# LSTM recurrence on one core: the cell of one half of the state in PSUM, the low state of the other by a scan, one product earlier

### What is the reference?

```python
def step(carry, xw_t):                  # 256 times; xw = x @ Wx + b
    prev_h, prev_c = carry              # 8 x 256 each
    a = xw_t + prev_h @ Wh              # Wh: 256 x 1024
    i = jax.nn.sigmoid(a[:, :H])
    f = jax.nn.sigmoid(a[:, H:2 * H])
    o = jax.nn.sigmoid(a[:, 2 * H:3 * H])
    g = jnp.tanh(a[:, 3 * H:])
    next_c = f * prev_c + i * g
    next_h = o * jnp.tanh(next_c)
    return ((next_h, next_c), next_h)

x = x + _L0_cond_ref(x, cond_1024, Wx, Wh, b)      # the LSTM
ys = cond_1024 / 16
d = jax.lax.rsqrt(jnp.einsum('bi,io->bo', ys * ys, weight * weight) + EPS)
x = x + jnp.einsum('bsi,io->bso', x * ys[:, None, :], weight) * d[:, None, :]
```

### What does the change do?

The cell of half 0 moves from SBUF into a PSUM bank (`spare_ps`), while that of half 1 stays in SBUF. The forget gate is taken in two activations, one for each half, and f*c in two products. The o gate and tanh of the cell of half 1 go into every third element of one row (`state_in`), and the high state of half 1 into every third element of `H_hi1`; the low state of half 1 is then one scan over these rows, which no longer reads the full state. The full state of half 1 is made last in the step. TensorE does one product of g of half 1 (high state of half 0) earlier, ahead of its wait for the high state of half 1, and its o products of half 0 wait for the second forget activation. Ahead of the steps, products of the start state move in front of the transpose of the weights' maxima; the four products of the demodulation's norm are spread over four steps; behind the steps, the last residual, its modulation and the products go half by half, with the transposes of the residual behind the products.

```diff
-        cells = [sb(f"cells{q}", [P, KC, SLOTS * N]) for q in range(2)]
+        cells1 = [sb(f"cells1{q}", [P, SLOTS * N]) for q in range(2)]
         forget = [sb(f"forget{q}", [P, KC, N]) for q in range(2)]
-        so = [sb(f"so{q}", [P, KC, N]) for q in range(2)]
-        tc = [[sb(f"tc{q}{h}", [P, N]) for h in HALVES] for q in range(2)]
-        H_hi = [sb(f"H_hi{h}", [P, WIN, WIN, N], F16) for h in HALVES]
-        H_lo = [sb(f"H_lo{h}", [P, WIN, WIN, N], F16) for h in HALVES]
+        so0 = [sb(f"so0{q}", [P, N]) for q in range(2)]
+        tc0 = [sb(f"tc0{q}", [P, N]) for q in range(2)]
+        state_in = [sb(f"state_in{q}", [P, SLOTS * N]) for q in range(2)]
+        H_hi0 = sb("H_hi0", [P, WIN, WIN, N], F16)
+        H_lo0 = sb("H_lo0", [P, WIN, WIN, N], F16)
+        H_hi1 = sb("H_hi1", [P, WIN, WIN, N, SLOTS], F16)
+        H_lo1 = sb("H_lo1", [P, WIN, WIN, N, SLOTS], F16)
+        H_hi = [H_hi0[:], H_hi1[..., SLOTS - 1]]
+        H_lo = [H_lo0[:], H_lo1[..., SLOTS - 1]]
         ig_ps = [[pb(f"ig_ps{q}{h}", [P, 4, BT, N]) for h in HALVES] for q in range(2)]
         fo_ps = [pb(f"fo_ps{q}", [P, 4, BT, N]) for q in range(2)]
         spare_ps = pb("spare_ps", [P, 512])
+        cells = [(spare_ps[:, (3 + q) * BT * N // 2:(3 + q) * BT * N // 2 + SLOTS * N], cells1[q][:])
+                 for q in range(2)]
         side_ps = pb("side_ps", [P, 512])
         y_ps = side_ps[:, 0:D]
         xT_ps = side_ps[:, D:D + KC * P]
...
         def slot(scan, i):
             return scan[..., i:SLOTS * N:SLOTS]
+        so = [[so0[q][:], slot(state_in[q], 1)] for q in range(2)]
+        tc = [[tc0[q][:], slot(state_in[q], 2)] for q in range(2)]
         def gates_of(scan, h):
...
                 if n == 0 and s == 1:
                     act.wait_ge(w1_loaded, 16)
                     nc.scalar.activation(w1_sq[:], w1_sb[:], ACT.Square).then_inc(w1_sq_ready, 1)
+                if n == 0 and s == 2:
+                    act.wait_ge(bias_ready, 1)
+                    nc.scalar.mul(bias_scaled[:], bias_parts[:], scale_w[0:3 * QUAD, :]).then_inc(bias_scaled_ready, 1)
                 if n == 1 and s == 3:
                     act.wait_ge(demod_turned, 1)
                     nc.scalar.copy(demod[:], y_ps[:, 0:D]).then_inc(demod_ready, 1)
...
             def step(n, s):
                 t, q, r = n * BT + s, n % 2, s % 2
                 act.wait_ge(f_summed, t)
-                nc.scalar.activation(forget[r][:], fo_ps[q][:, 0:KC, s, :], ACT.Sigmoid,
-                                     scale=unscale_reg).then_inc(forget_ready, 1)
+                for h in HALVES:
+                    nc.scalar.activation(forget[r][:, h], fo_ps[q][:, h, s, :], ACT.Sigmoid,
+                                         scale=unscale_reg).then_inc(forget_ready[h], 1)
                 for h in HALVES:
                     act.wait_ge(ig_summed[h], t)
                     nc.scalar.activation(gates_of(scan_in[r], h), ig_ps[q][h][:, 0:2, s, :], ACT.Tanh,
                                          scale=unscale_reg).then_inc(ig_ready[h], 1)
                 for h in HALVES:
                     act.wait_ge(o_summed[h], t)
-                    ins = nc.scalar.activation(so[r][:, h], o_at(q, h)[:, s, :], ACT.Sigmoid, scale=unscale_reg)
+                    ins = nc.scalar.activation(so[r][h], o_at(q, h)[:, s, :], ACT.Sigmoid, scale=unscale_reg)
                     if h == 1:
                         ins.then_inc(o1_read, 1)
                     act.wait_ge(c_ready[h], t + 1)
-                    nc.scalar.activation(tc[r][h][:], slot(cells[1 - r][:, h], 2), ACT.Tanh,
+                    nc.scalar.activation(tc[r][h], slot(cells[1 - r][h], 2), ACT.Tanh,
                                          scale=0.5).then_inc(tc_ready[h], 1)
                 side(n, s)
...
             def kept(t):
                 r = t % 2
-                dve.wait_ge(forget_ready, t + 1)
-                nc.vector.tensor_tensor(slot(scan_in[r][:, :, 1], 2), forget[r][:], slot(cells[r][:], 2),
-                                        ALU.mult).then_inc(kept_ready, 1)
+                for h in HALVES:
+                    dve.wait_ge(forget_ready[h], t + 1)
+                    nc.vector.tensor_tensor(slot(scan_in[r][:, h, 1], 2), forget[r][:, h], slot(cells[r][h], 2),
+                                            ALU.mult).then_inc(kept_ready[h], 1)
             def cell(t, h):
                 r = t % 2
                 if h == 0:
-                    dve.wait_ge(kept_ready, t + 1)
-                dve.wait_ge(ig_ready[h], t + 1)
-                nc.vector.tensor_tensor_scan(cells[1 - r][:, h], scan_in[r][:, h, 0], scan_in[r][:, h, 1], 0.0,
+                    dve.wait_ge(kept_ready[h], t + 1)
+                    dve.wait_ge(ig_ready[h], t + 1)
+                else:
+                    dve.wait_ge(ig_ready[h], t + 1)
+                    dve.wait_ge(kept_ready[h], t + 1)
+                nc.vector.tensor_tensor_scan(cells[1 - r][h], scan_in[r][:, h, 0], scan_in[r][:, h, 1], 0.0,
                                              ALU.mult, ALU.add).then_inc(c_ready[h], 1)
             def hidden_hi(t, h):
                 r, w = t % 2, (t + 1) % WIN
                 dve.wait_ge(tc_ready[h], t + 1)
-                nc.vector.tensor_tensor(H_hi[h][:, w, w, :], so[r][:, h, :], tc[r][h][:], ALU.mult).then_inc(hi_made[h], 1)
+                nc.vector.tensor_tensor(H_hi[h][:, w, w, :], so[r][h], tc[r][h], ALU.mult).then_inc(hi_made[h], 1)
             def hidden(t, h):
                 r = t % 2
-                nc.vector.tensor_tensor(H_all[:, t // BT % 2, h, t % BT, :], so[r][:, h, :], tc[r][h][:],
+                nc.vector.tensor_tensor(H_all[:, t // BT % 2, h, t % BT, :], so[r][h], tc[r][h],
                                         ALU.mult).then_inc(full_made[h], 1)
             def hidden_lo(t, h):
                 w = (t + 1) % WIN
+                if h == 1:
+                    dve.wait_ge(hi_made[1], t + 1)
+                    nc.vector.tensor_tensor_scan(H_lo1[:, w, w].rearrange("p s i -> p (s i)"), state_in[t % 2][:],
+                                                 H_hi1[:, w, w].rearrange("p s i -> p (s i)"), 0.0,
+                                                 ALU.mult, ALU.subtract).then_inc(lo_made[1], 1)
+                    return
                 dve.wait_ge(full_made[h], t + 1)
                 nc.vector.tensor_tensor(H_lo[h][:, w, w, :], H_all[:, t // BT % 2, h, t % BT, :], H_hi[h][:, w, w, :],
                                         ALU.subtract).then_inc(lo_made[h], 1)
...
                     if t == 0 and h == 0:
                         dve.wait_ge(hi_ready[1], 1)
                         split_lo(1, fog_cols, scale_w)
+                    if t == 0 and h == 1:
+                        split_lo(1, i_cols, scale_i)
                 if t == NB * BT - 1:
-                    for h in HALVES:
-                        dve.wait_ge(tc_ready[h], NB * BT)
-                        hidden(t, h)
                     return
-                for h in HALVES:
-                    hidden_hi(t, h)
-                    hidden(t, h)
-                for h in HALVES:
-                    hidden_lo(t, h)
-                if t == 0:
-                    split_lo(1, i_cols, scale_i)
+                hidden_hi(t, 0)
+                hidden(t, 0)
+                hidden_hi(t, 1)
+                hidden_lo(t, 0)
+                hidden_lo(t, 1)
+                hidden(t, 1)
                 side(n, s)
             dve.wait_ge(ys_rep_ready, KC)
...
                     step(n, s)
-            for h in HALVES:
+            late = slice(LATE, BT)
+            def last_hidden(h):
+                dve.wait_ge(tc_ready[h], NB * BT)
+                hidden(NB * BT - 1, h)
+            def last_residual(h):
                 dve.wait_ge(full_made[h], NB * BT)
-            late = slice(LATE, BT)
-            nc.vector.scalar_tensor_tensor(out=by_step(R)[:, :, late], in0=XT[:, (NB - 1) % XT_BUFS, :, late],
-                                           scalar=unscale[:], in1=H_all[:, 1, :, late], op0=ALU.mult,
-                                           op1=ALU.add).then_inc(R_late, 1)
-            dve.wait_ge(R_late, 1)
-            nc.vector.tensor_tensor(by_step(Z)[:, :, late], by_step(R)[:, :, late], ys_rep[:, :, late],
-                                    ALU.mult).then_inc(Z_late, 1)
+                nc.vector.scalar_tensor_tensor(out=by_step(R)[:, h, late], in0=XT[:, (NB - 1) % XT_BUFS, h, late],
+                                               scalar=unscale[:], in1=H_all[:, 1, h, late], op0=ALU.mult,
+                                               op1=ALU.add).then_inc(R_late, 1)
+            def last_modulate(h):
+                dve.wait_ge(R_late, h + 1)
+                nc.vector.tensor_tensor(by_step(Z)[:, h, late], by_step(R)[:, h, late], ys_rep[:, h, late],
+                                        ALU.mult).then_inc(Z_late, 1)
+            last_hidden(0)
```

(125 more changed lines are left out.)

### Where does the old version spend its time?

The page is one execution under the profiler, slowest core; times in us unless marked ns, Lnnn a source line. Parts: engine busy times, 40 slices in busy tenths (PEclk is TensorE's granted clock), DMA queues, the critical chain, the costliest instruction groups (busy, mean ns, idle before and its releaser), DMA issues.

```text
span 497.6 us, 31115 instructions
## 1 busy us (share of the span) xinstructions
PE 474.6 (95%) x13145; PEld 426.8 (86%) x13145; DVE 352.2 (71%) x2481; ACT 267.6 (54%) x1869; POOL 7.3 (1%) x19
## 2 busy tenths in 40 slices
PE   8999999999999999999999999999999999999996
PEld 5888988989888898988989888898988889888774
DVE  6577777776777767777676777767777776777775
ACT  3555555565555556555555655655555565555553
POOL 5000000000000000000000000000000000000000
PEclk9789999999999999999999999999999999999999
DMA  6000000000000000000010000000000000000000
GB/s 223 14 3 5 5 24 5 5 24 5 26 4 4 25 5 24 4 26 3 5 26 5 24 5 15 14 5 26 3 25 5 3 25 5 13 5 14 4 5 24
DMA packets 5660, 8.57 MB, mean 17 GB/s; under 512 B 624, under 2 KB 5008, under 8 KB 5520
## 3 DMA queue, kind: packets, MB, share of 16 engines
q1 hardware_dynamic: 5360, 6.44, 4.4%
q10 hardware_dynamic: 160, 0.14, 0.1%
HBM read 4.48 MB, written 2.10 MB: 13 GB/s over the span
## 4 chain that ended last, share of the span: by engine, by line
PE 73%; ACT 16%; DVE 7%; issue 3%; DVEq 0%
PE ig_ps L762 29%; PE fo_ps L762 22%; ACT scan_in L312 6%; DVE H_hi L458 6%; ACT so L316 5%; PE fo_ps L681 5%; PE ig_ps L767 5%; ACT tc L320 5%; PE fo_ps L767 3%; PE side_ps L696 3%; PE ig_ps L681 2%; PE side_ps L661 1%; PE side_ps L700 1%; PE side_ps L856 1%; DVE chunk_max L404 0%
## 5 line engine op out<-in xcount | busy, mean ns | idle before, releaser
L762 PE MATMUL ig_ps<-H_hi,wh_lo 128*128 128x32 f16 x2550 | 237.4, 176 | 0.0
L762 PE MATMUL ig_ps<-H_hi,wh_hi 128*128 128x32 f16 x2550 | 237.2, 176 | 0.0
L762 PE MATMUL fo_ps<-H_hi,wh_hi 128*128 128x32 f16 x1530 | 174.0, 181 | 16.8 <-DVE H_hi L458 2.5
L762 PE MATMUL fo_ps<-H_hi,wh_lo 128*128 128x32 f16 x1530 | 166.9, 176 | 0.0
L762 PEld LDWEIGHTS fo_ps<-H_hi,wh_hi 128*128 128x128 f16 x1530 | 108.9, 96 | 60.3 <-DVE H_hi L458 51.7
L762 PEld LDWEIGHTS ig_ps<-H_hi,wh_hi 128*128 128x128 f16 x2550 | 155.3, 96 | 0.0
L762 PEld LDWEIGHTS ig_ps<-H_hi,wh_lo 128*128 128x128 f16 x2550 | 155.3, 96 | 0.0
L308 ACT ACTIVATE forget<-fo_ps 128x16 f32<-128x16 f32 x255 | 46.9, 184 | 187.5 <-PE fo_ps L767 187.5
L762 PE MATMUL ig_ps<-H_lo,wh_hi 128*128 128x32 f16 x1275 | 147.8, 176 | 0.0
L767 PE MATMUL ig_ps<-H_lo,wh_hi 128*128 128x8 f16 x1275 | 139.9, 166 | 0.0
L442 DVE TENSOR_TENSOR scan_in<-forget,cells 128x16 f32<-128x16 f32 x256 | 47.0, 184 | 103.6 <-ACT forget L308 103.1
(11 more groups left out here) (119 smaller groups left out, 604.2 us busy)
## 6 DMA issues: line engine op xcount, KB each, us to landing
out_dram<-o_sb SPq DMA_DIRECT2D x16, 128.0 KB, 2.3
x_in<-in_x_dram SPq DMA_DIRECT2D x15, 128.0 KB, 2.8
wh_sb<-in_L_cond_Wh_dram SPq DMA_DIRECT2D x2, 512.0 KB, 4.6
wx_sb<-in_L_cond_Wx_dram SPq DMA_DIRECT2D x2, 512.0 KB, 5.8
w_sb<-in_L_cond_weight_dram SPq DMA_DIRECT2D x1, 256.0 KB, 6.4
x_in<-in_x_dram ACTq DMA_DIRECT2D x1, 128.0 KB, 5.1
bias_rows<-in_L_cond_b_dram SPq DMA_DIRECT2D x3, 4.0 KB
cond_sb<-in_cond_dram ACTq DMA_DIRECT2D x1, 8.0 KB
```

The lines of the kernel that those rows point to most:

```text
L762: return nc.tensor.matmul(to[:, window, :], w[:, k, cols], part[k][:, s % WIN], start=False, stop=True, skip_group_check=True)
```

### What were the times without the change?

| what | value |
|---|---|
| time, median of 3 runs | 498.53 us |
| time of the profiled execution | 499.44 us |
| its span | 497.6 us |
| granted TensorE clock, mean | 0.989 of full speed |
| TensorE matmul, busy | 474.6 us (95%), 13145 instructions |
| TensorE weight load, busy | 426.8 us (86%) |
| VectorE, busy | 352.2 us (71%), 2481 instructions |
| ScalarE, busy | 267.6 us (54%), 1869 instructions |
| chain of waits, by engine | PE 73%, ACT 16%, DVE 7%, issue 3% |

### What did the forecast say?

The prediction took the 256-turn loop, about 1.86 us a turn, as the bound, with three paths ending almost together before tanh of the cell. Step terms summed to about zero and the ends saved 1.5 to 2 us, hence 497.0 us (489 to 505).

### Faster or slower?

Run time went up by 0.79%.

The changed kernel takes 503.13 us (median of six runs, 501.37 to 504.62) against 499.19 us of the kernel before (six runs in all, 498.2 to 499.95): the ratio is 1.0079, with a 95% interval of 1.0056 to 1.0102. The change made the kernel slower by 0.8%. The clock is not the cause: at a mean granted clock of 0.992 the changed kernel took 502.0 and 502.3 us, a run of the kernel before 498.8 us. The profiled execution took 502.25 us, with a span of 500.4 us.

A forecast was written before the change was run, and what follows sets the result against it.

The forecast's parts named there:

- the second forget activation would delay the o products: In each step, the o products wait for a second forget activation, ending 0.24 us after the first starts, 0.06 us later.
- the cell's path alone sets the step: Faster case for each step: a gain of up to 0.03 us a step, about 489 us.
- the PSUM cell would shorten tanh of the cell: In each step, tanh reading the cell from PSUM falls from 0.21 us to about 0.17 us.
- the slower course: Second forget activation 0.09 us behind, taking 0.18 us, no PSUM cell gain: 0.04 us more a step, about 507 us; slower 0.33.
- a step's balance: Per step of the 256-turn loop: 0.01 + 0.06 - 0.02 - 0.05 us, or about zero.
- tanh closes up to the o gate: In each step, tanh of the cell, waiting for the o gate alone, follows it 0.02 us sooner.
- the early g product would fill a wait: On TensorE in each step, it fills the wait for the low state, putting the f sums some 0.01 us back.
- the ends would give 1.5 to 2 us: Outside the usual step: norm's products hide about 0.9 us, final transposes save 0.41 us, the start perhaps as much.

### Why was the prediction wrong?

The prediction was 497.0 us and a faster kernel at about even odds; the kernel became slower by 0.8%, 503.1 us. The main cause is the forget gate in two activations: with one activation again and all else of the change kept, the kernel took 491.8 us, 11.4 us less than the changed kernel and 7.0 us less than the kernel before (498.8 us). The prediction had this cost, at the right size; it failed where it set gains against it that were to make up for all of it, in every step.

**That the second forget activation would delay the o products, and these the o gate: right.** It was put at 0.06 us, and 0.06 us is what the trace shows between the two ends: one activation of 16 elements took 0.18 us; two of 8 elements took 0.25 us from the start of the first to the end of the second. The o products of half 0 write the PSUM tile that these activations read, wait for the second one, and start 0.07 us later, 1.02 us into the step instead of 0.95 us; the other 0.01 us are the f sums that come later. In the changed kernel nothing else ends as late: its chain of waits goes from the o products through the o gate and tanh of the cell to the high state. With one activation the o products start at 0.96 us and a step falls from 1.86 to 1.82 us, 0.03 us below the kernel before; that much the prediction had named for the case that the cell's path alone sets the step. The Trainium skill says on this, in "ScalarE: Activation LUTs", section "What ACT_TABLE_LOAD costs", that activations in a row overlap by about 93 ns; the trace agrees, with two of 0.174 us within 0.25 us, an overlap of 0.10 us.

**That the PSUM cell would shorten tanh of the cell by 0.04 to 0.05 us: right.** It went from 0.213 to 0.171 us. With the cell of half 0 back in SBUF the changed kernel takes 511.4 us at 1.90 us a step, 0.04 us more than before the change: this is the slower course that the prediction named, in which the gain of the PSUM cell stays out. In the Trainium skill, "VectorE: DVE Perf Modes", section "The TRN2 errata", the cycle table gives ScalarE 224 cycles of fixed cost from SBUF and 172 from PSUM at 1.2 GHz; as an estimate from that page the gap is 43 ns, and the trace agrees with 42 ns; within the changed kernel, with the cell of half 0 back in SBUF, it was 34 ns (0.205 against 0.171 us).

**That a step's balance is about zero: this is the step that failed.** It was summed as 0.01 us for the f sums, 0.06 us for the second activation, less 0.02 us that tanh closes up to the o gate and 0.05 us of shorter tanh, and taken as nothing for all steps alike. By the medians of the usual steps the o products came 0.07 us later, tanh closed up by 0.02 us, and the shorter tanh gave 0.04 us. So the two gains do not cover the delay: the usual step is longer by almost 0.01 us, which over 14 blocks makes 1.5 us, and with steps 9 and 14 (the next point) 3.0 us. The last term, the shorter tanh, is the one that was sized too large, by 0.01 us.

**That TensorE's other work would stay out of the way: not considered, and wrong.** With the o products later, what follows them in a step ends later too. Where the transposes of the residual (step 8 of a block) and of x (step 13) stand behind two products of x, TensorE reaches the next step's first product too late: the steps 9 and 14 take 1.91 instead of 1.855 us, 1.5 us over 14 blocks.

**That the early g product would fill a wait at a cost of 0.01 us: wrong in mechanism.** The wait that it was to fill had gone. The low state of half 1 is done 0.38 us into the step instead of 0.41 us, and by the split alone, without any other part of the change, the forget gate started 0.02 us earlier in the step. So the early product only pushed the f sums back, by 0.02 us. That the forget gate starts just 0.01 us later than before the change, as was forecast, is luck: it is the 0.02 us of this product, less the nearly 0.02 us that the split had brought. With it back in its old place the changed kernel takes 497.9 us, 5.2 us less, at 1.84 us a step.

**That the ends would give 1.5 to 2 us: nearly right in sum, some 1.4 us, not in its parts.** The way to the first high state became 0.79 us shorter, about twice what was put for it. The first block became 1.47 us shorter, but most of that because TensorE ran at half clock there for 3.4 us instead of 10.2 us: with only the forget gate split, the norm's products still in one step and 3.4 us at half clock, the first block took 31.51 us, against 31.08 us in the changed kernel, so that by estimate some 0.4 us are the change's, where 0.9 us were put. The end gave 0.21 us instead of 0.41 us: half by half, six VectorE operations stand where four did, and the first product still starts 0.14 us behind the first modulated half.

**What no term stood for: 2.1 us in eleven steps.** Two ran at half clock around 173 us and took 0.64 us too long. The other nine go with places where VectorE stood still about 0.3 us without a wait that the profile shows. Steps of the same kind appear in the trace of the kernel with nothing but the split (1.7 us in ten steps), where none stood out before. ScalarE's further instructions are not the cause: with one forget activation again the same nine steps stand out. VectorE's 256 further instructions, of the split f*c, were in both; whether they are the cause was not tried, and it stays open.

### What carries over to other kernels?

Where several paths end within 0.05 us of each other, as the cell, the o gate and the o products did here, cost each path to its end and take the latest: the split alone brought the cell forward by 0.02 us, and the o products, which wait for the last reader of their PSUM tile, became the end. An operation of 8 elements takes nearly as long as one of 16 (0.174 and 0.184 us), so splitting it to start one half earlier made everything that needs both halves 0.06 us later here. Where gains are to pay for such a delay, work out the sum also for the steps that carry other work; here two of 16 steps lost 0.055 us each, while the others lost 0.01 us. A product moved into a wait is free only while the wait is there; see in the trace of the whole change whether another part has removed it.

### What did the runs show of the hardware?

- ScalarE's tanh of 128 x 8 elements took 171 to 178 ns from PSUM and 205 to 214 ns from SBUF, in the means of the seven traces; VectorE's scan of 24 elements took 216 to 217 ns into PSUM and 207 to 208 ns into SBUF.
- TensorE's products of 32 columns lasted 180 ns in the mean where half of them read a float16 operand in every third element, and 176 ns in consecutive elements; the step of 1.86 us was no more than 0.003 us longer.
- The same kernel's runs differ in mean granted clock, and their times with it: of seven runs of the changed kernel with the g product back in its old place, those with a mean clock of 0.997 to 1.0 took 495.4 to 495.7 us, those with 0.979 to 0.986 took 497.9 to 498.5 us.
